# Routed feed-forward on one core: the tile list is ordered by a one-hot product and written from SyncE's queue; rows go ahead of results

## The chip, the cores and the metric

The kernel runs on one core of one Trainium2 chip. The metric is the device time of one execution in microseconds (us), as the median of several runs. Engines are named as in the profile: PE is TensorE's matmuls, PEld its weight loads, DVE is VectorE, ACT is ScalarE, POOL is GpSimd and SP is SyncE, whose queue issues most DMAs (SPq). PEclk is TensorE's granted clock as a share of full speed.

## The reference

The input is x of 16 sequences of 512 tokens with 512 features. A layer with a low-rank part is followed by a gelu; each token is routed to the 4 best of 16 blocks of a feed-forward network with hidden blocks of 128.

```python
z1 = einsum('bfi,bir->bfr', x, v[:, 0]) / 512
z = einsum('bfr,bor->bfo', z1, u[:, 0]) / 16
g = gelu(einsum('bfi,oi->bfo', x, W) + fc_bias + z + cond, exact)

prob = softmax(g @ w_router + b_router)          # 16 blocks
idx = top_k(prob, 4)
mask = (idx[:, :, None] == arange(16)).any(axis=1)
h = relu(einsum('nd,ebd->neb', g, w1b) + b1b)
y = einsum('neb,ebd,ne->nd', h, w2b, mask) + b2
out = x + y
```

## The kernel before, in words

**Slots.** The 8,192 tokens are 64 slots of 128, four to a batch (a batch is one of the 16 sequences; `NB` = 16, `SLOTS` = 64). Every engine runs a loop over slots `s` with `b, q = divmod(s, 4)`, and does in slot `s` its share of the layer of slot `s` and of what follows it. The gelu (L612, ACT) writes a slot's rows into a row buffer; there are three row buffers of four slots for the first six batches and two after, so from batch 6 on the gelu of slot `s` waits until the rows of slot `s` - 8 have landed in DRAM (semaphores `s_sc`). The router's logits, the choice of four blocks for each token and the place of each row are worked out once for a batch; DVE writes the row numbers at L878 (`ix`).

**Rows.** GpSimd's `place_rows` (L509 to L519) sends a slot's rows to the block they are routed to, into rings of rows in DRAM (`xg`), by four indirect DMAs (L516), one for each of the four choices. Behind each DMA stands a memset that serves as a pause (`rest`, L500).

**Tiles.** A tile is 512 rows of one block, later two halves of 256 of two blocks. There are 72 (`NTILE`), 49 of them full. Tile `j` runs in slot 30 + `j` (`LAG` = 30): SP loads its rows (`load_tile`, L337 to L365, two buffers `gr`), TensorE turns them (L1235), and does the first product (L1250, L1255) and, in the next slot, the second (L1283). ACT (L688) and DVE (L981) copy four results each to a result buffer, of which there are two up to tile 35, later three to five. GpSimd's `send` (L545) scatters a result to the place of its tokens in `yt`, in the slot behind. A result buffer is free again when its four sends have landed. Once all tiles are done, the four results of each token are added to x ("totals").

**The table.** Which rows a tile takes is told by `table` in DRAM, 128 rows of 8 numbers: the block, the first row of the ring, and the bounds. After each batch, up to 16 tiles may have become full, at most one for each block. TensorE's `positions(n)` (L1215, L1216) gives each block that has a new tile its row in the table; DVE's `tile_rows(n)` (L910 to L918) works out the row number (`tpos`) and the values (`tval`) in slot 4`n` + 8, in a chain of eight small operations; GpSimd's `place_tiles(n)` (L521 to L532) writes them by one indirect DMA of 16 rows (L528), with a memset of 512 columns behind it. Blocks without a new tile write to spare rows from 96 on. `load_tile(j)` reads its row of the table into a register of SP (L347) and waits for that table by `s_tb`.

**The order on GpSimd** is written out by hand in the loop of L554 to L570. In slots up to 32, and from 67 on, a slot's rows come first and then a tile's results; in slots 33 to 66 the results come first. `place_tiles(n)` stands at the end of slot 4`n` + 8, the last two at slots 69 and 72 (the table of half tiles).

Of the kernel before, what the change touches and what calls it, by code (L numbers as in the profile page):

```python
# [5 lines left out]
P = 128  # L6
NB = 16
# [30 lines left out]
REST_TABLE = 512  # L38
# [127 lines left out]
def adaln_ffn(nc, xT, xrow, fvT, fuT, cond, fc, wT, wrT, br, w1T, b1T, w2T, b2R, outT):  # L166
    with ExitStack() as ctx:
# [3 lines left out]
        def sem(name):  # L171
# [49 lines left out]
        tpos = sb("tpos", [NE, 1], I32)  # L221
# [27 lines left out]
        spare, ebase, cnt, fold, fnew, isnew, tover, tdif, twice, tsec, tnum, tskip = (  # L249
            small[:, n:n + 1] for n in range(12))  # L250
        lgT = fu[:, :]
# [23 lines left out]
        s_fv, s_fu, s_c, s_br, s_gb, s_ws, s_t0, s_tb, s_pad, s_b2 = (  # L275
            sem(n) for n in ("s_fv", "s_fu", "s_c", "s_br", "s_gb", "s_ws", "s_t0", "s_tb", "s_pad", "s_b2"))
# [9 lines left out]
        p_z, p_w, p_r, p_lt, p_rk, p_cnt, p_pos, p_tn, p_f1, p_y = (  # L286
            sem(n) for n in ("p_z", "p_w", "p_r", "p_lt", "p_rk", "p_cnt", "p_pos", "p_tn", "p_f1", "p_y"))
# [6 lines left out]
        v_sv, v_macc, v_ix, v_ta, v_tb, v_hl, v_w1, v_w2, v_p2, v_y, v_one, v_cnt, v_sum = (  # L294
            sem(n) for n in ("v_sv", "v_macc", "v_ix", "v_ta", "v_tb", "v_hl", "v_w1", "v_w2", "v_p2", "v_y", "v_one", "v_cnt", "v_sum"))
# [4 lines left out]
        def _(sp):  # L300
# [34 lines left out]
            r = [sp.alloc_register(f"r_sp{n}") for n in range(4)]  # L335

            def load_tile(j):  # L337
                b = unlocked_by(j)
                if j >= FULL:
                    sp.wait_ge(s_tb, 16 * (NB + 2))  # L340
                    b = NB - 1
                else:
                    sp.wait_ge(s_tb, 16 * (b + 1))
# [34 lines left out]
            for s in range(LAG + NTILE):  # L378
# [75 lines left out]
        def _(pool):  # L454
# [10 lines left out]
            for p, each, first in ((0, LRING, 0), (32, HALF, HALF), (64, 0, 1)):  # L465
# [7 lines left out]
            pool.iota(spare[:, :], [[0, 1]], base=96, channel_multiplier=1,  # L473
                      allow_small_or_imprecise_dtypes=True).then_inc(g_k, 1)
# [46 lines left out]
            def place_tiles(n):  # L521
                pool.wait_ge(v_tb, n + 1)
                if n == 0:
                    pool.wait_ge(s_t0, 16)
                else:
                    pool.wait_ge(s_tb, 16 * n)
                if n < NB:
                    pool.indirect_dma_start(out=table, out_offset=bass.IndirectOffsetOnAxis(ap=tpos[:, 0:1], axis=0),  # L528
                                            in_=tval[:, :, :].rearrange("e h f -> e (h f)"),
                                            in_offset=None).then_inc(s_tb, 16)  # L530
                    rest(4 * n + 8 if n < NB - 1 else SLOTS + 5, REST_TABLE)
                    return  # L532
                for h in range(2):
                    pool.indirect_dma_start(out=table.rearrange("r (h f) -> (r h) f", h=2),
                                            out_offset=bass.IndirectOffsetOnAxis(ap=thalf[:, h:h + 1], axis=0),
                                            in_=hval[:, h, :], in_offset=None).then_inc(s_tb, 16)
# [17 lines left out]
            for s in range(LAG + NTILE + 2):  # L554
                b, q = divmod(s, 4)
                j = s - LAG - 2
                first = s <= LAG + 2 or SLOTS + 3 <= s
# [7 lines left out]
                if q == 0 and 2 <= b <= NB:  # L565
                    place_tiles(b - 2)
                if s == 4 * (NB + 1) + 1:
                    place_tiles(NB - 1)
                if s == 4 * (NB + 1) + 4:
                    place_tiles(NB)  # L570
# [185 lines left out]
        def _(dve):  # L756
# [100 lines left out]
            def place(b):  # L857
# [3 lines left out]
                if b == 0:  # L861
                    dve.wait_ge(g_k, 11)
# [17 lines left out]
            def full_tiles(b):  # L880
# [3 lines left out]
                dve.wait_ge(v_cnt, b + 1)  # L884
                step(dve.tensor_scalar(cmp[:, :], thr[:, :], cnt[:, 0:1], None, ALU.is_le))
# [5 lines left out]
            def partial_tiles():  # L891

                step(dve.scalar_tensor_tensor(cnt[:, :], fold[:, :], -float(TILE), cnt[:, :], ALU.mult, ALU.add))
# [6 lines left out]
            def list_ends(n):  # L900

                if n == 0:
                    dve.wait_ge(g_k, 11)
                elif n < NB:
                    dve.wait_ge(s_tb, 16 * n)
# [4 lines left out]
            def tile_rows(n):  # L910

                dve.wait_ge(p_pos, n + 1)
                list_ends(n)
                step(dve.tensor_tensor(tdif[:, :], rps[0:NE, 452:453], spare[:, :], ALU.subtract))
                step(dve.scalar_tensor_tensor(tpos[:, :], tdif[:, :], isnew[:, 0:1], spare[:, :], ALU.mult, ALU.add))
                step(dve.tensor_tensor(tval[:, :, 1], tover[:, 0:1].broadcast_to([NE, 2]), hoff[:, :], ALU.add))
                step(dve.tensor_scalar(tval[:, :, 3], tover[:, 0:1].broadcast_to([NE, 2]), float(TILE - 1), None, ALU.add))
                dve.tensor_copy(fold[:, :], fnew[:, :]).then_inc(v_tb, 1)  # L918
                dve.wait_ge(v_tb, n + 1)

            def half_rows():

                dve.wait_ge(p_pos, NB + 1)
                list_ends(NB)
# [24 lines left out]
            def presplit_w2(e):  # L949
# [3 lines left out]
                if e == NE - 1:  # L953
                    dve.wait_ge(g_pace, 4 * SLOTS + 4 * (SLOTS + 5 - LAG) + NB)
# [84 lines left out]
            for s in range(LAG + NTILE + 1):  # L1039
# [30 lines left out]
                if s == 4 * (NB + 1) + 2:  # L1070
                    partial_tiles()
# [44 lines left out]
        def _(pe):  # L1116
# [50 lines left out]
            def router(s):  # L1167
# [42 lines left out]
            def positions(n):  # L1210
# [4 lines left out]
                pe.matmul(rps[0:NE, 452:453], ones[0:NE, 0:NE], tpair[:, 0:1], start=True, stop=False)  # L1215
# [154 lines left out]
```

## Time and profile before

| | us |
|---|---|
| median of 3 runs (lowest, highest) | 1194.65 (1190.51, 1197.63) |
| profiled execution | 1197.85 |
| its span | 1196.0 |
| busy: PE, DVE, POOL, ACT | 886.9, 833.1, 732.0, 582.9 |
| granted clock of TensorE, mean | 0.873 |

The profile comes from one execution, of which the span is the time from the first to the last recorded instruction. A row of a view says how long an engine was busy, or what ended its idle time: "idle before <- DMA" means that the wait ended when that DMA landed, "issue" that the engine waited for nothing that the profile shows. The durations of GpSimd's instructions leave out the time between them. The clock falls in the last part because TensorE does nothing there.

### The profile page before, as it was taken

How to read it: one execution, taken by the hardware profiler on the slowest of the kernel's cores; microseconds unless marked ns; L12 is line 12 of the kernel's file. 1: busy time of each engine (PE TensorE's matmuls, PEld its weight loads, DVE VectorE, ACT ScalarE, POOL GpSimd, SP SyncE). 2: the span in 40 equal slices, each digit the busy share in tenths (PEclk: the TensorE clock that was granted, in tenths of full speed). 3: DMA queues.
4: the chain of work that ended last, by engine and by line, in shares of the span. 5: the costliest groups of instructions: out<-in, count | busy, mean ns of one | idle time of the engine just before them, and what ended most of it. 6: DMA issues, size and time to landing. Idle time of an engine off the chain costs nothing.

```text
span 1196.0 us, 18508 instructions
## 1 busy us (share of the span) xinstructions
PE 886.9 (74%) x4924; PEld 696.9 (58%) x4924; DVE 833.1 (70%) x1964; ACT 582.9 (49%) x1061; POOL 732.0 (61%) x1072
## 2 busy tenths in 40 slices
PE   8998687999899899899989896899999960000000
PEld 6666565777686677677767674688888850000000
DVE  4453445667666677576757884777999849987777
ACT  5543445566565666576665664667666640000000
POOL 1588885888787888888878888555555550000000
PEclk9998797999899999999999898799999985555555
DMA  5797576788787878788877887678987669999999
GB/s 180 258 318 279 198 265 221 254 280 310 268 278 267 289 273 286 266 294 292 302 254 252 287 303 270 228 271 315 356 297 251 235 233 411 429 428 428 427 429 387
DMA packets 103238, 354.85 MB, mean 297 GB/s; under 512 B 29961, under 2 KB 29961, under 8 KB 92384
## 3 DMA queue, kind: packets, MB, share of 16 engines
q1 hardware_dynamic: 59104, 217.21, 52.6%
q0 software_dynamic: 43936, 136.37, 29.0%
q8 instruction: 41, 0.67, 0.2%
q14 instruction: 61, 0.50, 0.1%
q10 hardware_dynamic: 96, 0.10, 0.0%
HBM read 200.47 MB, written 169.65 MB: 309 GB/s over the span
## 4 chain that ended last, share of the span: by engine, by line
PE 56%; DMA 11%; DVE 11%; issue 7%; another core or an unknown queue 5%; ACT 4%; POOL 4%; ACTq 1%; DVEq 0%; SPq 0%; POOLq 0%
PE hid L1250 10%; PE lay L1142 10%; PE yps L1283 10%; DMA w2l<-yt 9%; PE trn L1235 8%; PE hid L1255 5%; DVE stx L997 3%; PE lay L1283 2%; PE hid L1128 2%; ACT gsb L629 2%; PE lay L1235 2%; PE trn L1163 2%; POOL yt L545 2%; DMA outT<-ys 2%
## 5 line engine op out<-in xcount | busy, mean ns | idle before, releaser
L545 POOL DMA_INDIRECT yt<-ys,ids x218 | 230.4, 1057 | 101.8 <-issue 46.4
L516 POOL DMA_INDIRECT xg<-grow,ix x224 | 225.7, 1008 | 89.7 <-DVE ix L878 54.1
L804 DVE TENSOR_TENSOR gsb<-trn,gsb 128x512 fp32r<-128x512 f32 x239 | 163.4, 689 | 161.0 <-ACT gsb L629 98.3
L1142 PE MATMUL lay<-w2l,xs 128*128 128x512 f32 x768 | 197.6, 408 | 0.0
L1235 PE MATMUL trn<-idf,gr 128*128 128x128 f32 x956 | 150.9, 282 | 34.3 <-issue 17.4
L1142 PEld LDWEIGHTS lay<-w2l,xs 128*128 128x128 f32 x768 | 147.4, 196 | 31.4 <-issue 0.2
L1235 PEld LDWEIGHTS trn<-idf,gr 128*128 128x128 f32 x956 | 118.2, 144 | 76.6 <-DVE gsb L804 27.4
L629 ACT ACTIVATE gsb<-trn 128x512 fp32r<-128x512 f32 x239 | 142.7, 597 | 32.4 <-PE trn L1235 22.7
L500 POOL MEMSET w2l<- 128x256 f32 (+1 forms) x428 | 148.2, 346 | 0.1
L1250 PE MATMUL hid<-gsb,w1c 128*128 128x512 f32 (+1 forms) x576 | 136.5, 381 | 8.3 <-ACT gsb L629 6.8
L657 ACT ACTIVATE hv<-hid,b1c 128x512 f32<-128x512 f32 (+1 forms) x94 | 52.7, 585 | 157.8 <-PE hid L1255 83.5
L1283 PE MATMUL yps<-w2c,hh 128*128 128x512 f32 x330 | 121.3, 449 | 4.4 <-ACT stx L688 2.0
L1250 PEld LDWEIGHTS hid<-gsb,w1c 128*128 128x128 f32 x576 | 97.4, 196 | 35.9 <-ACT gsb L629 20.0
L612 ACT ACTIVATE grow<-lay 128x512 f32<-128x512 f32 x56 | 33.5, 598 | 80.3 <-PE lay L1147 42.8
L1255 PE MATMUL hid<-gsb,w1c 128*128 128x512 f32 (+1 forms) x288 | 69.5, 365 | 0.0
L1283 PE MATMUL yps<-w2c,hl 128*128 128x512 f32 x165 | 67.3, 408 | 0.0
L981 DVE COPY ys<-yps 128x512 f32<-128x512 f32 x92 | 62.5, 682 | 1.5 <-PE yps L1283 1.4
L545 POOL DMA_INDIRECT yt<-stx,ids x40 | 43.2, 1081 | 28.0 <-issue 11.8
L688 ACT ACTIVATE ys<-yps 128x512 f32<-128x512 f32 x89 | 53.4, 600 | 6.7 <-PE yps L1283 4.9
L1255 PEld LDWEIGHTS hid<-gsb,w1c 128*128 128x128 f32 x288 | 51.4, 196 | 8.6
L1283 PEld LDWEIGHTS yps<-w2c,hh 128*128 128x128 f32 x330 | 51.5, 197 | 7.8 <-issue 4.0
L621 ACT ACTIVATE stx<-trn 128x512 f32<-128x512 f32 x64 | 38.2, 596 | 35.6 <-remote 22.6
(222 smaller groups left out, 1733.6 us busy)
## 6 DMA issues: line engine op xcount, KB each, us to landing
gr<-xg SPq DMA_DIRECT2D x49, 1056.0 KB
xs<-yt SPq DMA_DIRECT2D x16, 2048.0 KB, 19.5
w2l<-yt SPq DMA_DIRECT2D x15, 2048.0 KB, 19.6
gr<-xg SPq DMA_DIRECT2D x45, 528.0 KB
stx<-xT SPq DMA_DIRECT2D x64, 256.0 KB, 3.6
outT<-ys SPq DMA_DIRECT2D x31, 512.0 KB, 20.4
xg<-xrow SPq DMA_DIRECT2D x16, 528.0 KB
w2f<-xrow SPq DMA_DIRECT2D x16, 512.0 KB
```

The source lines that it names most:

```text
L500: pool.memset(idle, 0.0).then_inc(g_pace, 1)
L516: pool.indirect_dma_start(out=xg, out_offset=bass.IndirectOffsetOnAxis(ap=ix[:, row_buffer(b), q, k:k + 1], axis=0), in_=grows[row_buffer( ...
L545: pool.indirect_dma_start(out=yt, out_offset=bass.IndirectOffsetOnAxis(ap=ids[:, j % 8, c:c + 1], axis=0), in_=yss[result_buffer(j)][:, c, ...
L629: act.activation(gsb[:, :, HI, c * P:(c + 1) * P], turned[TURN_BANK[n]][:, :].rearrange("p (k t) -> p k t", k=KC), ACT.Copy).then_inc(a_tn, 1)
L688: act.activation(yss[result_buffer(j)][:, c, :], second_out[RESULT_BANK[4 * j + c]][:, :], ACT.Copy).then_inc(a_y, 1)
L804: dve.tensor_tensor(gsb[:, :, LO, c * P:(c + 1) * P], turned[TURN_BANK[n]][:, :].rearrange("p (k t) -> p k t", k=KC), gsb[:, :, HI, c * P: ...
L981: dve.tensor_copy(yss[result_buffer(j)][:, c, :], second_out[RESULT_BANK[4 * j + c]][:, :]).then_inc(v_y, 1)
L1142: pe.matmul(lay[s % 2][:, :], xs[:, b % 2, k, h, cols], wls[:, k, a, :], start=(k == 0 and a == HI and h == HI), stop=False)
L1235: last = pe.transpose(turned[TURN_BANK[n]][:, k * P:(k + 1) * P], gr[:, j % 2, c, k * P:(k + 1) * P], idf[:, :])
L1250: pe.matmul(hid[:, cols], w1x[h][:, a, k * P:(k + 1) * P], gsb[:, k, HI, cols], start=(h == 0 and k == 0 and a == HI), stop=False)
L1255: last = pe.matmul(hid[:, cols], w1x[h][:, HI, k * P:(k + 1) * P], gsb[:, k, LO, cols], start=False, stop=(h == len(parts) - 1 and k == KC ...
L1283: last = pe.matmul(second_out[RESULT_BANK[n]][:, :], hx[:, c * P:(c + 1) * P], w[a], start=(i == 0), stop=(i == 2))
```

## The change: what it does, and the diff

There are two parts.

The table. TensorE's `positions` now writes two products to two columns: the number of tiles so far and a block's place among the new tiles. DVE's `tile_rows` makes from the latter a matrix of 16 x 16 with a one where block and place meet (`onehot`); a new product of TensorE, `tile_list(n)`, puts block number and tile number in order of place, at the end of slot 4`n` + 9; a new piece of DVE, `tile_values(n)`, makes the table's rows of it in slot 4`n` + 10. The 16 rows are now contiguous, and SP writes them with one plain DMA from the first free row on (`store_tiles`, slot 4`n` + 10, behind `load_tile`), whose place it reads from SBUF into a register. Rows behind the last new tile are written over by the next batch's. GpSimd keeps the table of half tiles alone.

The order. In slots 33 to 66 GpSimd sends rows ahead of results, except in each fourth slot (`s % 4 == 3`).

```diff
+            def store_tiles(n):
+                sp.wait_ge(v_tab, n + 1)
...
+                sp.reg_load(r_tab, tbase[0:1, 0:1])
+                at = sp.snap(r_tab, min_val=0, max_val=P - NE)
+                sp.dma_start(table[bass.DynSlice(at, NE), :], tval[:, :, :].rearrange("e h f -> e (h f)")).then_inc(s_tb, 16)
...
                 if 2 <= j + 2 < NTILE:
                     load_tile(j + 2)
+                if q == 2 and 2 <= b <= NB + 1:
+                    store_tiles(b - 2)
...
-            def place_tiles(n):
...
-                    pool.indirect_dma_start(out=table, out_offset=bass.IndirectOffsetOnAxis(ap=tpos[:, 0:1], axis=0),
...
-                    rest(4 * n + 8 if n < NB - 1 else SLOTS + 5, REST_TABLE)
...
-                first = s <= LAG + 2 or SLOTS + 3 <= s
+                first = s <= LAG + 2 or SLOTS + 3 <= s or s % 4 != 3
                 if 0 <= s - 7 < SLOTS and first:
                     place_rows((s - 7) // 4, (s - 7) % 4)
...
-                if q == 0 and 2 <= b <= NB:
-                    place_tiles(b - 2)
...
             def tile_rows(n):
...
+                dve.tensor_copy(tbase[:, :], rps[0:NE, 452:453]).then_inc(v_k, 1)
...
+                dve.scalar_tensor_tensor(onehot, thr[:, :], tdif[:, 0:1], isnew[:, 0:1].broadcast_to([NE, NE]),
+                                         ALU.is_equal, ALU.mult).then_inc(v_k, 1)
...
+            def tile_values(n):
+                dve.wait_ge(p_tab, n + 1)
...
+                if q == 2 and 2 <= b <= NB:
+                    tile_values(b - 2)
...
+                if b > 1 and half == 1:
+                    pe.wait_ge(v_tab, b - 1)
...
+            def tile_list(n):
+                pe.wait_ge(v_tb, n + 1)
+                if n > 0:
+                    pe.wait_ge(v_tab, n)
+                if n < NB - 1:
+                    pe.wait_ge(v_lg, n + 2)
+                pe.matmul(rps[0:NE, 454:456], onehot, tpair[:, :], start=True, stop=True).then_inc(p_tab, 1)
...
                 if q == 1 and 2 <= b <= NB:
+                    tile_list(b - 2)
                     turn_logits(b - 1)
```

Three places show it in the order of instructions; what a row waits for stands in brackets. The first is GpSimd around slots 40 and 41 (`xg<-grow,ix` are rows, `yt<-ys,ids` results). Before, the end of slot 40's rows, the table, and slot 41's results:

```order
L500 MEMSET w2l 128x256 [waits g_pace]
L516 DMA xg<-grow,ix 102400x528
L500 MEMSET w2l 128x256 [waits g_pace]
L528 DMA table<-tval,tpos 128x8 [waits s_tb,v_tb]
L500 MEMSET w2l 128x512 [waits g_pace]
L545 DMA yt<-ys,ids 32768x512 [waits a_y]
L500 MEMSET w2l 128x256 [waits g_pace]
L545 DMA yt<-ys,ids 32768x512 [waits v_y]
```

Now, at the same place, the end of slot 40's results and the beginning of slot 41's rows:

```order
L548 DMA yt<-ys,ids 32768x512 [waits a_y]
L512 MEMSET w2l 128x256 [waits g_pace]
L548 DMA yt<-ys,ids 32768x512 [waits v_y]
L512 MEMSET w2l 128x256 [waits g_pace]
L528 DMA xg<-grow,ix 102400x528 [waits v_ix]
L512 MEMSET w2l 128x256 [waits g_pace]
L528 DMA xg<-grow,ix 102400x528
```

The table is gone, and the rows of slot 41 follow the results of slot 40, where before the results of slot 41 stood ahead of them.

The second is SP where a table is written, behind the load of a tile (`gr<-xg`, `tabi<-table`) and ahead of the load of x (`stx<-xT`):

```order
L374 DMA gr<-xg 128x2112
L376 DMA tabi<-table 128x8
L344 TENSOR_LOAD tbase [waits s_tb,v_tab]
L346 ISA
L347 DMA table<-tval 16x8
L304 DMA stx<-xT 128x512 [waits v_xl]
```

Before, the load of x followed on the tile's two DMAs:

```order
L362 DMA gr<-xg 128x2112
L364 DMA tabi<-table 128x8
L304 DMA stx<-xT 128x512 [waits v_xl]
L347 TENSOR_LOAD table [waits s_tb]
L362 DMA gr<-xg 128x2112
```

The third is TensorE at the end of slot 4`n` + 9, between a tile's second product and the turning of the next batch's logits; the row of L1254 is new, the others are as before:

```order
L1320 MATMUL yps<-w2c,hl 128x512
L1254 MATMUL rps<-tpair,cmp 16x2 [waits v_lg,v_tab,v_tb]
L1213 MATMUL rps<-sumk,fu 128x16 [waits g_s,v_lg]
L1213 MATMUL rps<-sumk,fu 128x16 x3
L1166 MATMUL lay<-w2l,xs 128x512 [waits a_gel]
```

## Rows read from the trace of the kernel before

**Rows 1.** The page's slices: busy tenths in 40 slices of 29.9 us.
```profile
POOL 1588885888787888888878888555555550000000
```

**Rows 2.** Stages B, C, E: us; busy PE, PEld, DVE, ACT, POOL; PEclk; DMA share; GB/s.
```profile
210.00:640.00 430.00, 403.19 (x2172) 311.88 (x2172) 286.56 (x810) 264.95 (x470) 360.68 (x534) 0.98 0.81 278
640.00:760.00 120.00, 96.45 (x470) 73.61 (x468) 86.77 (x221) 71.11 (x129) 101.69 (x153) 0.89 0.77 270
985.00:1196.00 211.00, 0.00 (x0) 0.00 (x0) 176.41 (x150) 0.00 (x0) 0.00 (x0) 0.50 0.99 418
```

**Rows 3.** The chain by line in 210:417 and 417:478, and one piece of the second.
```profile
by line: PE yps L1283 17.9%; PE lay L1142 16.3%; PE trn L1235 12.5%; PE hid L1250 10.6%; issue 8.1%; another core or an unknown queue 6.2%; PE hid L1255 5.3%; PE hid L1128 3.7%; PE trn L1163 3.3%; DVE gsb L804 2.7%; PE rps L1178 1.6%; PE la
by line: POOL yt L545 25.9%; POOL xg L516 24.8%; POOL w2l L500 17.2%; issue 14.8%; DMA xg<-grow,ix 10.5%; another core or an unknown queue 7.0%; POOL table L528 1.4%; ACT grow L612 1.0%; POOLq L545 0.6%; POOLq L514 0.3%; ACT stx L621 0.0%; 
468.62 6.41 DMA xg<-grow,ix
```

**Rows 4.** Gelus of B that waited for rows: waits (total, times, longest); timeline, the longest.
```profile
ACT grow L612 <- DMA xg<-grow,ix: 8.6, 4, 3.4
475.05 0.60 ACT L612 ACTIVATE grow<-lay 128x512 f32<-128x512 f32 x1 [3.45 <-DMA xg<-grow,ix]
```

**Rows 5.** Timeline of GpSimd: a table in A; a tile's results in B, and what follows.
```profile
183.45 0.86 POOL L528 DMA_INDIRECT table<-tval,tpos  x1 [0.17 <-issue]
184.31 0.54 POOL L500 MEMSET w2l<- 128x512 f32 x1
185.02 0.98 POOL L516 DMA_INDIRECT xg<-ys,ix  x1 [0.17 <-issue]
...
282.40 1.21 POOL L545 DMA_INDIRECT yt<-ys,ids  x1 [0.17 <-issue]
...
287.54 0.99 POOL L545 DMA_INDIRECT yt<-ys,ids  x1 [0.17 <-issue]
...
289.01 0.97 POOL L516 DMA_INDIRECT xg<-grow,ix  x1 [0.16 <-issue]
```

**Rows 6.** Groups of GpSimd's instructions in B: the table.
```profile
L528 POOL DMA_INDIRECT table<-tval,tpos x8 | 6.9, 858 | 1.3 <-issue 1.3
```

**Rows 7.** Timeline of GpSimd: the gap behind A.
```profile
208.70 1.16 POOL L516 DMA_INDIRECT xg<-grow,ix  x1 [12.14 <-DVE ix L878]
```

**Rows 8.** Timeline in C: the last indices; rows 60 begin; a table; rows 63 end.
```profile
676.16 0.36 DVE L878 TENSOR_SCALAR ix<-top 128x16 int32<-128x16 f32 x1
679.57 1.46 POOL L516 DMA_INDIRECT xg<-grow,ix  x1 [0.17 <-issue]
717.03 0.86 POOL L528 DMA_INDIRECT table<-tval,tpos  x1 [0.17 <-issue]
723.40 0.97 POOL L516 DMA_INDIRECT xg<-grow,ix  x1 [0.17 <-issue]
```

**Rows 9.** Waits in B (the fourth: in A); groups: a product in B, a small operation.
```profile
PE trn L1235 <- DVE gsb L804: 15.0, 11, 3.4
POOL yt L545 <- ACT ys L688: 19.2, 17, 3.1
SPq L304 <- DVE xs L782: 209.4, 22, 13.0
PE rps L1187 <- DVE fu L832: 9.5, 3, 4.1
L1215 PE MATMUL rps<-tpair,ones 16*16 16x1 bf16 x8 | 1.3, 166 | 0.0
L914 DVE TENSOR_TENSOR small<-rps,small 16x1 f32<-16x1 f32 x16 | 2.3, 146 | 0.5
```

**Rows 10.** Timeline: copies into a result buffer, and the last send of tile 33.
```profile
302.96 0.60 ACT L688 ACTIVATE ys<-yps 128x512 f32<-128x512 f32 x1
660.00 1.24 POOL L545 DMA_INDIRECT yt<-ys,ids  x1 [0.17 <-DMA tabi<-table]
668.74 0.59 ACT L688 ACTIVATE ys<-yps 128x512 f32<-128x512 f32 x1
```

More of the change, by code:

```diff
@@ L274, in adaln_ffn @@
         s_x = [sem(f"s_x_{n}") for n in range(4)]
[L275 to L276 removed]
+        s_fv, s_fu, s_c, s_br, s_gb, s_ws, s_t0, s_tb, s_pad, s_b2, s_th = (
+            sem(n) for n in ("s_fv", "s_fu", "s_c", "s_br", "s_gb", "s_ws", "s_t0", "s_tb", "s_pad", "s_b2", "s_th"))
         s_sc = [[sem(f"s_sc_{n}_{q}") for q in range(4)] for n in range(3)]
@@ L293, in adaln_ffn @@
                              "v_k", "v_sub", "v_keep", "v_ms"))
-        v_sv, v_macc, v_ix, v_ta, v_tb, v_hl, v_w1, v_w2, v_p2, v_y, v_one, v_cnt, v_sum = (
-            sem(n) for n in ("v_sv", "v_macc", "v_ix", "v_ta", "v_tb", "v_hl", "v_w1", "v_w2", "v_p2", "v_y", "v_one", "v_cnt", "v_sum"))
+        v_sv, v_macc, v_ix, v_ta, v_tb, v_hl, v_w1, v_w2, v_p2, v_y, v_one, v_cnt, v_sum, v_tab = (
+            sem(n) for n in ("v_sv", "v_macc", "v_ix", "v_ta", "v_tb", "v_hl", "v_w1", "v_w2", "v_p2", "v_y", "v_one", "v_cnt", "v_sum", "v_tab"))
         block = ctx.enter_context(nc.Block())
@@ L339, in load_tile @@
                 if j >= FULL:
-                    sp.wait_ge(s_tb, 16 * (NB + 2))
+                    sp.wait_ge(s_th, 32)
                     b = NB - 1
@@ L519, in place_rows, with place_halves @@
                     rest(4 * b + q + 7, REST)
[L521 to L532 removed]
+            def place_halves():
+                pool.wait_ge(v_tb, NB + 1)
+                pool.wait_ge(s_tb, 16 * NB)
                 for h in range(2):
@@ L912, in tile_rows @@
                 dve.wait_ge(p_pos, n + 1)
[L913 to L917, printed above, removed]
+                if n == 0:
+                    dve.wait_ge(g_k, 10)
+                else:
+                    dve.wait_ge(s_tb, 16 * n)
@@ new lines, in tile_rows @@
+                chain[0] += 1
+                dve.tensor_copy(tbase[:, :], rps[0:NE, 452:453]).then_inc(v_k, 1)
+                chain[0] += 1
+                dve.tensor_copy(tpair[:, 0:1], hval[:, 0, 0:1]).then_inc(v_k, 1)
+                chain[0] += 1
+                dve.tensor_scalar(tover[:, :], fold[:, :], RING - 0.5, -float(RING), ALU.is_gt, ALU.mult).then_inc(v_k, 1)
+                step(dve.tensor_scalar(tdif[:, :], rps[0:NE, 453:454], float(TILE), float(TILE), ALU.mult, ALU.add))
@@ L1214, in positions @@
                     pe.wait_ge(v_tb, n)
-                pe.matmul(rps[0:NE, 452:453], ones[0:NE, 0:NE], tpair[:, 0:1], start=True, stop=False)
-                pe.matmul(rps[0:NE, 452:453], upper[0:NE, 0:NE], tpair[:, 1:2], start=False,
+                last = n == NB
+                o = 452 if last else 453
+                pe.matmul(rps[0:NE, 452:453], ones[0:NE, 0:NE], tpair[:, 0:1], start=True, stop=not last)
+                pe.matmul(rps[0:NE, o:o + 1], upper[0:NE, 0:NE], tpair[:, 1:2], start=not last,
                           stop=True).then_inc(p_pos, 1)
+            def tile_list(n):
[5 more added lines that the diff above has]
+                pe.matmul(rps[0:NE, 454:456], onehot, tpair[:, :], start=True, stop=True).then_inc(p_tab, 1)
             r = [pe.alloc_register(f"r_pe{n}") for n in range(6)]
```

52 lines of the change are left out of this document (33 added, 19 removed).

## The prediction

> **What bounds the kernel now.** I read the page's slices first, then the stages, the chain, GpSimd's own rows, and last the waits of single instructions. The slices [rows 1] show five stages: GpSimd is busy from the second slice to about the twenty-fifth, then at half, and from slice 34 on only DMA and DVE work. I cut the span by them, and [rows 2] gives what the argument needs of the stages: A, 0 to 196 us (the layer alone; GpSimd sends rows); a gap of 14 us in which GpSimd does nearly nothing [rows 7]; B, 210 to 640 (layer and tiles together, GpSimd sends rows and results); C, 640 to 760 (tiles, with the last rows); D, 760 to 985 (tiles alone); E, 985 to 1196 (totals, DMA share 0.99). The change touches A, B and C. D and E keep their work and their order.
>
> In B, TensorE is busy 403.19 of 430 us at a granted clock of 0.98 of full speed (the level of 2.4 GHz), and GpSimd 360.68 [rows 2]. GpSimd's share understates it: ahead of each DMA lies about 0.16 us of issue that no busy time counts [rows 5]; with 534 / 2 = 267 pairs of a DMA and a memset in B that is another 43 us, 404 in all. So both engines are nearly full, and the busy shares can't say which of them ends a wait. The chain can [rows 3]: from 210 to 417 it is TensorE's lines, with no line of GpSimd among the large ones, and from 478 to 640 it reads the same way; from 417 to 478 it is GpSimd, one instruction behind the other, and it ends in the landing of rows, 6.41 us after their issue, for which a gelu had waited [rows 4]. GpSimd sets the time in B where a gelu has no free row buffer: four waits, 8.6 us in all, the longest 3.45 [rows 4]. In C, GpSimd runs through: from 679.57 to 724.37 us it sends rows 60 to 63 with three tiles' results between, and one table [rows 8].
>
> **The change part by part.**
> *GpSimd without the table.* One table costs it 183.45 to 185.02 us, 1.57 us from start to start [rows 5]: 0.86 of DMA, 0.54 of memset, the rest issue. Sixteen go: 25.1 us. Of the sixteen, six lie in A, eight in B [rows 6], two in C. By the recorded durations (0.86 + 0.54) it would be 16 x 1.40 = 22.4 us. The Trainium skill (Perfetto Trace Analysis, GPSIMD Engine Instruction) advises the start-to-start spacing and calls the reported spans of this engine unreliable; by it the sum's table term in C has 1.57 us to give, by the spans 1.40. The trace agrees with the spacing: the 0.17 us between is time in which the next DMA can't begin.
> - In A the 6 x 1.57 = 9.4 us are covered: GpSimd stands idle 12.14 us ahead of 208.70, waiting for the indices of the next batch, which DVE writes [rows 7]. It would stand idle 21.5 instead. Term 0. If that cover were gone, 9.4 us would be the gain's bound.
> - In B the 8 x 1.57 = 12.6 us count only where the chain is GpSimd's. That is one table between 417 and 478, and it ends in a wait that the next part removes as well. Term 0; the bounds are 0 and -12.6.
> - In C GpSimd begins rows 60 at 679.57, 3.05 us after their indices were written (676.16 + 0.36), and ends rows 63 at 724.37 (723.40 + 0.97), without a pause, with one table in between [rows 8]. Without tables it can begin up to 3.05 us sooner and needs 1.57 less: 0 to -4.6 us for the landing of rows 63, on which the load of the last full tiles waits. I take -3, since part of C is TensorE's, at a granted clock of 0.89 [rows 2].
>
> *Rows ahead of results.* A tile's four results take 282.40 to 289.01, about 6 us [rows 5], with DMA and memset each. In the new order rows of three slots out of four go about 6 us (and with the table, 7.6) sooner; those of the first slot of a batch keep their place behind the results, where they wait for their indices anyway. The four waits are those of the gelu of slots 37, 49, 51 and 55 (counted from the first gelu in the trace), for the rows of slots 29, 41, 43 and 47: none is the first of its batch, and the longest is 3.45 us, less than 6 [rows 4]. So all 8.6 us go, and I take them as time of TensorE, since the layer can't go on while its gelu is held: term -8.6. The bound above is TensorE's whole idle time in B, 430 - 403.19 = 26.8 us; below it is 0, if what waits next (DVE's gsb, 15.0 us in 11 waits of TensorE in B [rows 9]) ends as late. What is late next is TensorE itself.
>
> *Results behind rows.* Three of four tiles' results leave about 6 us later. In B the last send of tile 5 begins at 287.54 [rows 5] and the first copy into the same buffer at 302.96 [rows 10]: 15.4 us, of which a DMA in flight takes some 6.4 (the landing in rows 3). 15.4 - 6.4 - 6 leaves 3 us. Cost 0 in B, thinly. In C tile 33's last send begins at 660.00 and tile 35's copy at 668.74: 8.7 us, of which 6.4 is flight [rows 10]. Here 6 us of delay shows, up to 3.7 us, for tile 34 or 35, unless GpSimd is ahead by then. Taken as 0, bounded by +7.4 (two tiles).
>
> *TensorE.* Sixteen products of 16x16 by 16x2. The nearest rows are the two products of the positions, of which the row shows 166 ns [rows 9]: 16 x 0.16 = +2.6 us if none of it is hidden, which I take, since TensorE is the bound. Their wait for v_lg is that of the instruction behind them; the waits on v_tb and v_tab are one slot and three slots old.
>
> *DVE.* 64 more instructions net of 0.15 us [rows 9]: some 10 us of busy time over 16 batches, 0.6 us a batch. In B, DVE is busy 286.56 of 430 [rows 2]: hidden. In A three waits of TensorE on DVE's fu come to 9.5 us [rows 9], so some could show. Term 0, bounds 0 and +5 (half of it).
>
> *SyncE.* Sixteen register loads and DMAs behind load_tile. Queued behind each: the next load of x. Its queue waits 209.4 us in B for DVE's xs [rows 9] and this lies within it. The wait on v_tab holds nothing up: the load of x just ahead waits for an xs that DVE writes later in the same slot than the table. Term 0. The table is first read three slots after its write. What DVE's next tile_rows waits for (s_tb) is two slots old.
>
> **Sum**: -8.6 - 3 + 2.6 = -9.0 us. The profiled execution took 1197.85 us, so 1188.9 against it; it lies 3.2 us above the median of 1194.65, and against that the forecast is **1185.6 us**.
>
> **The rivals.**
> 1. *Nothing comes of it.* In B the DMA engines are busy 0.81 of the time [rows 2]; rows and results are the same bytes, sent in another order. If flight and not issue makes the gelu late (6.41 us of it in rows 3), the rows land sooner by less than 6 us, since results, rows and loads share the engines; and TensorE, at 94%, meets its next wait instead. Time 1194.65 + 2.6 - (0 to 4) = 1193 to 1197. Against it: rows issued 6 us sooner land sooner, and E shows that the engines can be at 0.99. The Trainium skill (DMA: Bandwidth & Descriptors, Rules for kernel authors) says that moving DMAs between issuing engines adds no bandwidth and only saves the time of issue; on that rule the table's part is worth its 1.57 us of issue and nothing else.
> 2. *More than the sum.* Both engines are nearly full, and delays pass from one to the other: GpSimd waits 19.2 us in B for ACT's results [rows 9], time that rows ahead of results would fill, and the eight tables free 12.6. If TensorE's idle time in B shrinks from 26.8 to 8 and C gains 4.6: -19 - 4.6 + 2.6 = -21, 1174. Against it: the chain is TensorE's but for the 61 us from 417 to 478 [rows 3].
> 3. *Slower: results too late.* There are two result buffers until tile 36. The point from which it decides is a slack under 6 us after the flight; B has some 9 (15.4 - 6.4), C 2.3 (8.7 - 6.4). If flights in the new order are longer, as rows then stand ahead of results in the same queue, by 3 us or more, three of four tiles in B lose up to 1 us, say half (34 x 0.75 x 0.5 = 12.8 us), and C loses 7.4, against gains of 8.6 and 3: 12.8 + 7.4 + 2.6 - 11.6 = +11, 1206; with half of B's loss +5, 1199. Forecast of this case: 1199 to 1206. Against it: no row of B shows a result copy that waits for a DMA.
> 4. *The change does less than it says*: the rows of each batch's first slot, and A, keep their order; it does not touch D and E. It is a part of case 1.
>
> **How the numbers follow.** A measurement of this kernel can tell about 0.5%, 6 us, from no change. The sum, -9, is not far beyond that; with the bounds of its terms (-17 to 0) it gives a gain over 6 us in some two thirds of its chance. Chances: the forecast 0.47, of which 0.38 over 6 us; case 2, 0.19; cases 1 and 4, 0.18; case 3, 0.16, of which 0.13 slower by over 6 us. Faster 0.38 + 0.19 = 0.57; slower 0.13; within it 0.30. The range leaves out the far part of case 2 (under 1170, some 0.06) and the worse part of case 3 (over 1202, some 0.10): 1170 to 1202.
>
> **What would show it.** In the profile after: no DMA wait at the gelu line in B (right), or still several us (the order's step is wrong). The idle time of GpSimd at 196 to 209 grows from 12.1 to about 21. TensorE's busy share of B rises from 0.94. The chain between 417 and 478 is TensorE's. Rows 63 end some 10 us earlier. If copies of results (the copy lines of ACT and DVE) show waits for the sends of yt, case 3 holds. The prediction is wrong if B is no shorter though the gelu waits are gone: then the buffers were not what held TensorE up.

## The result, and the profile after

The changed kernel takes **1216.98 us** in the median of ten runs (1204.98 to 1225.37), the kernel before, measured beside it, 1200.05 us (1190.51 to 1208.83): a ratio of 1.0123, 95% interval 1.0074 to 1.0173. By the ratio that is slower by 14.8 us, where 9.0 us of gain were forecast, and above the range. The profiled execution is a quick one of its kind, 1201.8 us (span 1200.0), 4 us above the one profiled before, so the two profiles show only part of the loss. Later comparisons have their own runs of the kernel before; on two of five occasions these took 1168 us and not 1197 to 1199, so that ratios, not times, are compared unless both kernels ran on the same occasion.

What the change was meant to do, it did. First the waits of single instructions after, from 210 to 640 (engine, line, what it waited for: total, times, longest):

```profile
POOL yt L548 <- ACT ys L687: 39.9, 14, 8.8
...
PE trn L1272 <- DVE gsb L803: 13.1, 14, 2.9
...
ACT grow L611 <- DMA xg<-grow,ix: 0.9, 1, 0.9
```

Of the gelu's 8.6 us of waits for rows [rows 4] one of 0.9 is left, and TensorE waits for DVE no longer than it did (15.0 in [rows 9]). GpSimd, however, now waits 39.9 us for ACT's results, where it waited 19.2 [rows 9]. Next the chain after, by line, from 417 to 478, where it had been GpSimd's [rows 3]:

```profile
by line: PE yps L1320 16.5%; PE lay L1166 16.4%; issue 13.5%; PE trn L1272 12.8%; PE hid L1287 12.8%; PE hid L1292 6.0%; PE trn L1187 3.6%; PE rps L1204 2.8%; DVE gsb L803 2.3%; PE rps L1213 1.6%; PE lay L1171 1.5%; DVE hl L986 1.1%; DVE xs
```

It is TensorE's now. Yet the stage got no shorter. Here is stage B after, with the columns of [rows 2], and C below it:

```profile
210.00:640.00 430.00, 407.62 (x2163) 309.66 (x2162) 285.26 (x835) 265.82 (x469) 344.94 (x514) 0.98 0.80 276
640.00:760.00 120.00, 97.55 (x498) 74.66 (x496) 89.02 (x233) 73.90 (x134) 100.77 (x149) 0.95 0.78 280
```

TensorE's busy time in B rose from 403.19 to 407.62 us, as the forecast said of its share (0.94 to 0.95). But it did 2163 instructions in it, eight of them the new products, where before it did 2172. A busier engine with no more work behind it is no progress: the same matmuls took longer, or stood longer in its queue. The last gelu shows that the stage ends no sooner. Before (ACT's timeline at the end of B):

```profile
634.57 0.60 ACT L612 ACTIVATE grow<-lay 128x512 f32<-128x512 f32 x1 [2.08 <-issue]
```

After:

```profile
635.00 0.60 ACT L611 ACTIVATE grow<-lay 128x512 f32<-128x512 f32 x1 [2.08 <-issue]
```

In C, GpSimd's timeline after has rows that answer to [rows 7, 8]: the gap behind A, the first rows of slot 60, and the last of slot 63.

```profile
206.04 1.16 POOL L528 DMA_INDIRECT xg<-grow,ix  x1 [7.64 <-DVE ix L877]
...
685.43 0.97 POOL L528 DMA_INDIRECT xg<-grow,ix  x1 [7.19 <-DVE ix L877]
...
728.12 1.92 POOL L528 DMA_INDIRECT xg<-grow,ix  x1 [0.17 <-issue]
```

The gap shrank to 7.64 us where 21 were expected, since part of GpSimd's idle time moved ahead of the batch before it: that batch now begins at 174.56 after a wait of 11.07 us for its indices, where it began at 171.75 without one, and all such waits up to 212 us rose from 51.1 to 57.7 us. Rows 60 now stand 7.19 us waiting for indices: these are written at 684.98, 8.8 us later than before, so the time saved by dropping the table is not used, and rows 63 begin their last DMA at 728.12, where it had been 723.40. TensorE is what comes late there: ahead of these indices it waits 2.32 us for DVE (until 652.51) and 3.66 us for ACT (until 667.51), and then does the eight products of L1287 in 3.76 us, where eight took 2.12 at 656.97.

### The profile page after: what moved, and what is told of

The parts are those of the page before. It is cut to its first block, busy times and chain, and to the rows that moved or that the text cites. A ratio compares the mean times of both kernels' runs of the same rounds, so it can differ in the third digit from the quotient of the medians.

```text
span 1200.0 us, 18682 instructions
## 1 busy us (share of the span) xinstructions
PE 887.3 (74%) x4940; PEld 691.7 (58%) x4940; DVE 833.0 (69%) x2028; ACT 586.5 (49%) x1061; POOL 709.1 (59%) x1039
## 4 chain that ended last, share of the span: by engine, by line
PE 51%; DVE 14%; DMA 12%; issue 12%; ACT 4%; another core or an unknown queue 3%; SPq 2%; ACTq 1%; POOL 1%; DVEq 0%; POOLq 0%
PE lay L1166 13%; DMA w2l<-yt 9%; PE yps L1320 8%; PE hid L1287 8%; PE trn L1272 7%; PE hid L1292 4%; DVE stx L1018 3%; PE hid L1152 2%; DVE gsb L803 2%; PE trn L1187 2%; ACT gsb L628 2%; DMA outT<-ys 2%; PE rps L1213 2%; PE lay L1171 2%
## 5 line engine op out<-in xcount | busy, mean ns | idle before, releaser
L1272 PEld LDWEIGHTS trn<-idf,gr 128*128 128x128 f32 x956 | 115.2, 142 | 75.5 <-DVE gsb L803 30.9
L1287 PE MATMUL hid<-gsb,w1c 128*128 128x512 f32 (+1 forms) x576 | 135.7, 379 | 18.2 <-issue 13.9
L512 POOL MEMSET w2l<- 128x256 f32 x412 | 139.5, 339 | 0.1
L1287 PEld LDWEIGHTS hid<-gsb,w1c 128*128 128x128 f32 x576 | 96.4, 194 | 45.2 <-issue 16.0
L656 ACT ACTIVATE hv<-hid,b1c 128x512 f32<-128x512 f32 (+1 forms) x94 | 52.7, 585 | 139.2 <-PE hid L1292 62.9
L1292 PE MATMUL hid<-gsb,w1c 128*128 128x512 f32 (+1 forms) x288 | 68.8, 361 | 0.0
L620 ACT ACTIVATE stx<-trn 128x512 f32<-128x512 f32 x64 | 38.2, 597 | 41.5 <-remote 19.7
L781 DVE TENSOR_TENSOR xs<-stx,xs 128x512 fp32r<-128x512 f32 x64 | 43.7, 687 | 19.9 <-ACT xs L584 12.4
L1292 PEld LDWEIGHTS hid<-gsb,w1c 128*128 128x128 f32 x288 | 50.7, 193 | 8.6
```

The source lines that it names most:

```text
L512: pool.memset(idle, 0.0).then_inc(g_pace, 1)
L1272: last = pe.transpose(turned[TURN_BANK[n]][:, k * P:(k + 1) * P], gr[:, j % 2, c, k * P:(k + 1) * P], idf[:, :])
L1287: pe.matmul(hid[:, cols], w1x[h][:, a, k * P:(k + 1) * P], gsb[:, k, HI, cols], start=(h == 0 and k == 0 and a == HI), stop=False)
L1292: last = pe.matmul(hid[:, cols], w1x[h][:, HI, k * P:(k + 1) * P], gsb[:, k, LO, cols], start=False, stop=(h == len(parts) - 1 and k == KC ...
```

## The experiments

The texts on record name theories by letters. T: the table's new path costs (TensorE's products, SyncE's DMAs). O and L: the new order costs, L with the loss growing with the number of slots whose rows go ahead. D: what costs are like pieces side by side, results behind results and rows behind rows. P and P2: what counts is GpSimd's pace, the spacing of its DMAs. Each kernel ran beside the kernel before. The table gathers them by occasion. The last two columns are summed from the waits of the profile between 210 and 640 us: ACT's and DVE's waits that end by no releaser that the trace shows ("remote" in its rows; only one core runs), and the gelu's waits for rows.

| run | kernel | before, us | ratio [95%] | remote | gelu |
|---|---|---|---|---|---|
| – | before, after (profiles above) | 1200.05 | 1.0123 [1.0074, 1.0173] | 36.7, 39.2 | 8.6, 0.9 |
| e1_order | order alone | 1168.30 | 0.9992 [0.9960, 1.0025] | 36.1 | 0.9 |
| e2_table | table alone | " | 0.9976 [0.9943, 1.0008] | 9.3 | 12.9 |
| e3_again | after | " | 0.9995 [0.9952, 1.0039] | 18.3 | 0 |
| e4_again | after | 1197.56 | 1.0098 [1.0050, 1.0146] | 49.1 | 0 |
| e5_order | order alone | " | 1.0111 [1.0066, 1.0157] | 49.1 | 0 |
| e6_table | table alone | " | 0.9918 [0.9872, 0.9965] | 13.5 | 6.8 |
| e7_short_rest | before, pause 64 | " | 1.0871 [1.0814, 1.0927] | 97.6 | 0 |
| e8_all_rows | before, rows ahead in every slot | 1199.15 | 1.0263 [1.0171, 1.0356] | 44.8 | 0 |
| e9_q0 | before, ahead in one of four | " | 1.0062 [1.0018, 1.0106] | 45.3 | 3.4 |
| e10_q12 | before, ahead in two of four | " | 1.0139 [1.0062, 1.0216] | 61.3 | 2.7 |
| e11_rest288 | table alone, pause 288 | " | 0.9830 [0.9751, 0.9910] | 11.8 | 13.8 |
| e12_after288 | after, pause 288 | 1196.69 | 0.9864 [0.9819, 0.9908] | 34.8 | 2.4 |
| e13_before288 | before, pause 288 | " | 0.9882 [0.9831, 0.9932] | 37.6 | 3.1 |
| e14_rest352 | table alone, pause 352 | " | 0.9722 [0.9685, 0.9760] | 0 | 85.1 |
| e15_table | table alone | " | 0.9961 [0.9925, 0.9997] | 20.0 | 8.7 |
| e16_after352 | after, pause 352 | 1168.26 | 0.9940 [0.9911, 0.9969] | 0 | 45.2 |
| e17_before352 | before, pause 352 | " | 1.0125 [1.0083, 1.0167] | 0 | 89.4 |
| e18_rest448 | table alone, pause 448 | " | 1.0218 [1.0174, 1.0261] | 0 | 104.3 |

**Which part costs: e1 to e6, e15.** "Order alone" is the kernel before with one line changed; "table alone" is after with the old line:

```diff
 # e1, e5: before
-                first = s <= LAG + 2 or SLOTS + 3 <= s
+                first = s <= LAG + 2 or SLOTS + 3 <= s or s % 4 != 3
 # e2, e6, e15: after
-                first = s <= LAG + 2 or SLOTS + 3 <= s or s % 4 != 3
+                first = s <= LAG + 2 or SLOTS + 3 <= s
```

> The kernel before with the new order on GpSimd alone (rows ahead of results in three of four slots of 33 to 66); the table stays with GpSimd. Theory O (the order costs: results that leave about 6 us later, or rows and results that collide in flight): the whole loss of the change is here, 1.010 to 1.018 of the kernel before. Theory T (the table's new path costs: TensorE's wait for the product, DVE's values ahead of the next xs, SyncE's write): no loss here, 0.99 to 1.003, and the gelu of stage B no longer waits for rows. Theory P (GpSimd, freed of 25 us, runs ahead and its transfers collide): little loss here, under 1.005, since GpSimd keeps its work.

> The changed kernel with the old order on GpSimd: results first in slots 33 to 66, the table on the new path. Theory T: the whole loss, 1.010 to 1.018. Theory O: no loss, 0.99 to 1.003. Theory P: most of the loss, 1.007 to 1.018, as GpSimd is freed of the table here too; T and P are then still to be told apart.

> The changed kernel once more, on the same chip as the two halves: 1.007 to 1.017 of the kernel before if the first comparison holds here. If the loss is TensorE's clock, the mean granted clock of its runs is lower than that of the kernel before, and time plus clock deficit do not add up to more than before; if it is waits, the time less the clock's deficit is some 15 us above that of the kernel before.

The first occasion told nothing of a loss: all three kernels are within 0.3% of before, and so is the change itself. It tells one thing all the same. The table alone keeps the old order and 12.9 us of gelu waits in six, and is no slower than the kernels without them. So the three ran again, on another chip.

> The changed kernel a third time, since it was 1.2% slower in the first comparison and no slower (0.9995) in the second, on another chip whose kernel before took 1168 us instead of 1200. Theory C (the chip decides): where the kernel before takes about 1195 us or more, the ratio is 1.007 to 1.017; where it takes about 1170, 0.995 to 1.004. Theory N (scatter between sets of runs, no real loss): 0.995 to 1.005 whatever the time of the kernel before.

> The new order alone once more, on the chip of this comparison. If the changed kernel is slower here: 1.007 or more by theory O (the order costs), under 1.003 by theory T (the table's path costs). If it isn't slower: 0.995 to 1.005.

> The table's new path alone once more, the old order kept. If the changed kernel is slower here: 1.007 or more by theory T, under 1.003 by theory O. If it isn't slower: 0.995 to 1.005, although the gelu of stage B waits for rows here (12.9 us in 6 waits at the last look).

> The table's new path, old order, pause of 256 columns, a third time, beside the three others on one chip: 0.987 to 0.997 where the kernel before takes about 1198, 0.994 to 1.001 where it takes 1168.

There the order alone costs 1.1% (13.3 us), the whole change 1.0%, and the table alone gains 0.8% and, on a third chip, 0.4% (9.8 and 4.7 us). T falls: the sixteen products and DMAs cost nothing that shows, and the loss is the order's. The parts don't add up: beside the table the order costs 1.8% (1208.84 against 1189.39 us, e4 and e6). The two profiles that follow exaggerate this, as e4's is its slowest execution (1218.38) and e6's one of its quickest (1182.12). Stage B in e4, which has it, with the columns as before:

```profile
210.00:640.00 430.00, 398.36 (x2060) 302.50 (x2059) 273.68 (x798) 254.69 (x448) 331.62 (x495) 0.95 0.77 265
```

And in e6, the table alone, on the same chip:

```profile
210.00:640.00 430.00, 410.17 (x2242) 313.37 (x2241) 295.81 (x865) 272.30 (x484) 353.44 (x530) 1.00 0.83 285
```

In the same 430 us, e4's TensorE does 2060 instructions and e6's 2242, at a mean granted clock of 0.95 against 1.00: e4 has stretches at the 1.2 GHz level, e6 none. By the rows the clock makes 0.05 x 430 = some 21 us of it (an estimate: time at full clock that is missing). What stands ahead of such a stretch in e4 is this (timelines of ACT and TensorE; the bracket is the idle time before, and what ended it):

```profile
458.00 0.60 ACT L611 ACTIVATE grow<-lay 128x512 f32<-128x512 f32 x1 [1.15 <-PE lay L1171]
461.69 0.60 ACT L620 ACTIVATE stx<-trn 128x512 f32<-128x512 f32 x1 [3.09 <-PE trn L1272]
464.00 0.69 ACT L656 ACTIVATE hv<-hid,b1c 128x512 f32<-128x512 f32 x1 [1.72 <-remote]
```

```profile
459.32 1.07 PE L1292 MATMUL hid<-gsb,w1c 128*128 128x512 f32 x4
460.23 0.60 PE L1272 MATMUL trn<-idf,gr 128*128 128x128 f32 x4
...
463.30 0.40 PE L1320 MATMUL yps<-w2c,hl 128*128 128x512 f32 x1
466.02 1.11 PE L1272 MATMUL trn<-idf,gr 128*128 128x128 f32 x4 [2.33 <-issue]
466.79 1.20 PE L1320 MATMUL yps<-w2c,hh 128*128 128x512 f32 x2
```

The products of L1292 are recorded as done at 460.39; the relu that waits for them (`hv`, L656) begins at 464.00, 3.6 us later, and the trace names no releaser. In between ACT did the copy of L620, itself after a wait of 3.09 us, and then stood idle for the last 1.72 us. TensorE's records have no gap around those products, up to 461.53, so the result came late although they show it as done. TensorE then has no instruction from 463.70 to 466.02; the granted clock is 0.71 from 464 to 466 and 0.50 behind that, and the next transposes take 1.11 us where they took 0.60. The Trainium skill (Perfetto Trace Analysis, Tensor Engine Instruction) says that the end of a matmul in the profile is computed from its size, not observed; this trace agrees, as ACT still waited, until 464.00, for a product recorded as done at 460.39. Such waits are the table's "remote" column: 49 us in e4 and e5, 13.5 in e6. Their sum does not measure the loss: e1 has 36.1 us and loses nothing, e8 and e9 have 44.8 and 45.3 us and lose 2.6% and 0.6%.

**How many slots: e8 to e10.** Again one line of the kernel before, with `first = True` (e8), `... or s % 4 == 0` (e9), `... or s % 4 in (1, 2)` (e10).

> The kernel before with rows ahead of results in every slot of 33 to 66, the fourth too. Rows and results then alternate strictly, as in the kernel before; no two slots' rows and no two tiles' results stand next to each other, but all results leave some 6 us later, and results of each fourth tile stand behind rows that wait for their indices. Theory L (late results or early rows cost): 1.010 or more, at least as bad as the order of the change, which was 1.011 where the kernel before took 1198. Theory D (the doubled pieces cost: two slots' rows, R0 and R1, and two tiles' results run together once in each batch): 1.000 to 1.004. On a chip where the kernel before takes about 1168 neither shows.

> The kernel before with rows ahead of results in slots with s % 4 == 0 alone: R0 and R1 run together once in each batch, and so do two tiles' results, as in the change; only R1 is early and only one tile of four late. Theory D: 1.008 or more, like the whole order. Theory L: a third of the order's loss, about 1.004. Half-clock time in 210 to 640 us should go with the time: some 0.75 us of time for each us of it, by the runs so far.

> The kernel before with rows ahead of results in slots with s % 4 equal to 1 or 2: R1 and R2 run together, R2 and R3 are early, and R0, which waits for its indices, stands alone as before. Theory D: 1.008 or more. Theory D0 (it is R0 and R1 together, right behind the choice of a batch, that costs): 1.000 to 1.004. Theory L: two thirds of the order's loss, about 1.007.

One slot in four costs 0.6%, two 1.4%, three (e5) 1.1%, four 2.6%. By their intervals four is clear of one and of three, and one, two and three overlap; so a loss that grows with the number (L) is borne out at its ends alone, and four has a cost that the others lack. From the waits of e8:

```profile
POOL xg L516 <- DVE ix L878: 48.4, 7, 13.4
```

With rows ahead in each batch's first slot, GpSimd waits 48.4 us for indices, up to 13.4 at a time. D can't be the whole: in e8 rows and results strictly alternate, with no like pieces side by side, and it is the slowest of the four. As e8 has that wait of its own, it doesn't show that like pieces cost nothing in the other three.

**GpSimd's pace: e7, e11 to e14.** The pause behind each of GpSimd's DMAs is made shorter or longer:

```diff
 # e7 (before)
-REST = 256
-REST_TABLE = 512
+REST = 64
+REST_TABLE = 64
 # e13 (before), e12 (after), e11 (table alone)
-REST = 256
+REST = 288
 # e14 (table alone)
-REST = 256
+REST = 352
```

> The kernel before with GpSimd's pauses cut: the memset behind each of its DMAs writes 64 columns instead of 256, and 64 instead of 512 behind the table. It takes some 0.2 us from each of 456 issues, 90 us of GpSimd's work in all, against the 25 us of the table. If GpSimd sets the time in B or C (my prediction's term for C, and case 2): 0.985 or less. If TensorE sets it: 0.995 to 1.005, with the idle time of GpSimd grown by what was saved.

Less to do for GpSimd, and the kernel is 8.7% slower. Stage B of e7:

```profile
210.00:640.00 430.00, 371.26 (x1911) 287.67 (x1910) 252.99 (x730) 235.87 (x419) 270.25 (x461) 0.94 0.71 245
```

And from its waits in B:

```profile
POOL yt L545 <- ACT ys L688: 94.7, 41, 4.8
...
ACT hv L657 <- remote: 72.4, 18, 5.6
```

The gelu never waits for rows; the DMA engines move less (245 GB/s, 278 in [rows 2]); TensorE's results are late, at L657 alone 72.4 us; and GpSimd waits for them. A row DMA follows the one ahead by 1.29 us here and by 1.46 in the kernel before.

> The table's new path alone with a memset of 288 columns instead of 256 as GpSimd's pause: some 0.04 us more for each of 440 issues, 18 us, less than the 25 us that the table gave back. Cutting the pauses cost 8.7%, so a longer pause may give something: 0.985 to 0.992 where the kernel before takes 1198, if the pace of GpSimd's transfers is what drops TensorE's clock; 0.99 to 1.00 if the pace is good enough as it is.

> The changed kernel, table and order, with GpSimd's pause at 288 columns instead of 256. Theory P2 (what costs is that GpSimd's transfers follow each other too closely; the order only makes it worse at the edge): the order's loss is gone or nearly, 0.98 to 0.992 where the kernel before takes about 1198. Theory L2 (the order costs by itself, whatever the pace): the order's 1 to 2% remain on top of what the longer pause gives, 0.993 to 1.005.

> The kernel before with the pause at 288 columns and nothing else: 15 us more of GpSimd's work, and the table still on it. If the pace alone makes the gain of the kernel with both (0.983): 0.983 to 0.993. If it needs the 25 us that the table gives back: 0.995 to 1.005, or slower.

> The table's new path, old order, with a pause of 352 columns: some 0.12 us more for each of 440 issues than with 256, 53 us, about 1 us a slot. If a still wider spacing helps: under 0.98. If GpSimd then sets the time: above 0.99, with row waits at the gelu of more than 30 us in stage B.

With 288 columns a row DMA follows by 1.48 us, 0.02 more, and the kernel before gains 1.2%. The change's loss is gone with it: after at 288 and before at 288 are 0.9864 and 0.9882, and their intervals overlap nearly whole. These two differ by the table as well, which alone gained 0.4 to 0.8% at 256, so a small loss by the order isn't excluded; the table alone at 288 had 0.9830, on another occasion. At 352 (1.54 us) the table alone is the fastest of its occasion, 1162.44 us, 2.8% under before. Its stage B, and one line of its waits there:

```profile
210.00:640.00 430.00, 413.85 (x2259) 320.33 (x2258) 305.18 (x900) 272.70 (x496) 385.86 (x538) 0.98 0.84 289
```

```profile
ACT grow L611 <- DMA xg<-grow,ix: 85.1, 21, 9.7
```

That kernel has ten times the waits that the forecast counted as TensorE's time, 85.1 us in 21, and not one "remote" wait. It ends B 40 us earlier than the change does (its last gelu is at 594.97). But nearly half of that (18.5 us, by the rows behind the gap) is won ahead of B, where GpSimd sends rows alone and no order was changed. The first 196 us of e14, and of e15, the same kernel at 256 columns on the same chip:

```profile
0.00:196.00 196.00, 177.78 (x1004) 132.98 (x1005) 113.96 (x446) 107.65 (x186) 144.42 (x233) 0.98 0.78 276
0.00:196.00 196.00, 165.17 (x896) 123.79 (x897) 94.58 (x406) 94.62 (x162) 131.35 (x222) 0.93 0.74 254
```

TensorE does 1004 instructions against 896, at a granted clock of 0.98 against 0.93. ACT and DVE have no "remote" wait there in e14, and 69.3 us of them in e15 (76.9 in the kernel before, in less than half of B's time). The rows behind the gap begin at 187.50 in e14 and at 203.15 in e15: 15.7 of the 28.9 us by which these two profiles differ. With e13 it is the same: these rows begin at 195.14, 13.6 us sooner than in the kernel before as profiled first [rows 7], and its whole profile is 11.3 us shorter. So what the pause changes does not need rows and results behind each other; it is there with rows alone.

**Too long a pause: e16 to e18.** The same edit, to 352 in after (e16) and before (e17), and to 448 in the table alone (e18).

> After with the pause behind each of GpSimd's DMAs at 352 columns in place of 256. If the order loses only because results follow rows too closely (pace), it comes out like the table alone at 352, 0.965 to 0.980. If the order has a cost of its own, it stays about 1.3% above that, 0.980 to 0.992.

> Before with the pause at 352 columns. If pace is all that counts, 0.970 to 0.982 (the table's path, still on GpSimd, gives back 0.4 to 0.8%). If GpSimd is by then the bound, as it still issues the table too, 0.985 to 1.00, with waits of the gelu for rows well over the 85 us that the table alone had at 352.

> The table alone with the pause at 448 columns. GpSimd then needs about 0.1 us more for each of some 540 DMAs than at 352, 27 us of it in the stage where layer and tiles run together: if GpSimd is the bound there by now, slower than at 352 by 15 to 30 us (0.985 to 1.00). If pace still wins, 0.960 to 0.975.

All three ratios lie above what was expected; this was an occasion on which before itself took 1168 us. Against each other they say this. None has a "remote" wait. The gelu's waits in e17, expected well over e14's 85 us, are 89.4. Before at 352 is bound by GpSimd; its chain from 210 to 640, by line:

```profile
by line: POOL xg L516 24.3%; POOL yt L545 22.9%; POOL w2l L500 19.5%; issue 9.7%; DMA tabi<-table 5.2%; DMA xg<-grow,ix 4.9%; PE yps L1283 1.4%; PE lay L1142 1.3%; PE hid L1250 1.3%; POOL table L528 1.3%; PE trn L1235 1.1%; ACT gsb L629 0.8
```

Two thirds of it are GpSimd's lines. At that pace the very change of this study pays: after takes 1161.34 us, before 1182.57, 21 us more on the same chip. The same chain of e16:

```profile
by line: PE lay L1166 11.7%; PE yps L1320 11.5%; PE hid L1287 9.1%; POOL yt L548 8.5%; issue 8.1%; PE trn L1272 7.7%; POOL xg L528 6.3%; POOL w2l L512 5.8%; DMA yt<-ys,ids 4.3%; PE hid L1292 4.3%; DMA xg<-grow,ix 3.1%; PE trn L1187 2.4%; AC
```

GpSimd's lines are down to a fifth. And 448 columns are too many even for the table alone (1193.09 us): GpSimd's three lines are over three quarters of its chain from 210 to 640. The best versions are the table alone and after, both at 352, at 1162.44 and 1161.34 us on two occasions on which before took 1196.69 and 1168.26; they beat the kernel before by 2.8% and 0.6%, and ran neither against each other nor beside after at 256.

## Why the prediction was wrong, by its own steps

- **Rows ahead of results, -8.6: this step failed.** Its first half held: the gelu waits went, by rows sent sooner. Its second half, "I take them as time of TensorE", did not. e2 and e14 carry 12.9 and 85.1 us of such waits and are not slower for it, and B ended no sooner without them: in the forecast's own words, "the buffers were not what held TensorE up". A wait at the gelu is not a wait of TensorE. During the longest of the four, which ended at 475.05 [rows 4], TensorE in the kernel before did this:

```profile
468.95 2.99 PE L1142 MATMUL lay<-w2l,xs 128*128 128x512 f32 x12
471.78 0.39 PE L1147 MATMUL lay<-w2l 98*128 98x512 f32 x1
472.50 0.64 PE L1178 MATMUL rps<-stx,wrz 128*32 128x256 f32 x8 [0.34 <-DVE lsub L864]
473.07 0.65 PE L1163 MATMUL trn<-idf,grow 128*128 128x128 f32 x4
473.66 0.17 PE L1208 MATMUL rps<-ones,macc 128*16 128x1 bf16 x1
473.76 2.11 PE L1250 MATMUL hid<-gsb,w1c 128*128 128x512 f32 x8
```

It went on with the router and with a tile's products, idle for 0.34 us, and that for DVE; in the other three waits it is not idle at all. The chain between 417 and 478 was read as 61 us that GpSimd sets, but the end of B did not move when it ceased to be GpSimd's.
- **Missing was a term for what GpSimd's rhythm does to TensorE.** The edit was priced only in waits that it takes away or adds. The order alone costs 1.1% (e5), about 13 us, on a kernel that is otherwise untouched. The whole change costs nothing that shows when the pause is 26 ns longer (e12 against e13; memsets of 342 and 368 ns), and a shorter pause alone costs 8.7% (e7). In the slow cases more of TensorE's results come late ("remote", 49 us in e5, 97.6 in e7, 36.7 in the kernel before) and its clock falls to the lower level for stretches (in B 0.97 in e5, 0.95 in e4, 0.94 in e7). That the late results make the loss is argued from this, not shown: their sum does not follow it.
- **Results behind rows, 0 (bound +7.4): held in B.** No copy of ACT or DVE in B waits for a send in the profile after (in e8 one does, 2.7 us). The third rival, slower at 1199 to 1206 by full result buffers, had the sign and not the mechanism. The bounds of the terms don't add up to the -17 to 0 that the prediction names: with every gain at 0, the costs reach 7.4 + 2.6 + 5 = +15.0 us. That this is about the size measured is chance, as none of the three shows.
- **C, -3: failed.** It supposed that GpSimd's own run decides when rows 63 leave. Their batch's indices came 8.8 us later, behind a late TensorE, so GpSimd stood waiting, and they left 4.7 us later.
- **The table, 0 in B (bounds 0 and -12.6): mis-sized.** Alone it gains 4.7 to 9.8 us (e15, e6), and nothing clear where before takes 1168 us (e2). Where GpSimd is the bound it may count for more; after against before at 352, 21 us, has it and the order together and doesn't separate them. The Trainium skill (DMA: Bandwidth & Descriptors, Rules for kernel authors) holds that moving DMAs to another engine saves time of issue and adds no bandwidth; the gain of 4.7 to 9.8 us lies within the 25.1 us of issue that went from GpSimd, so no run here speaks against it.
- **TensorE, +2.6: not seen.** The sixteen products take 0.17 us each as counted; the table alone is not slower for them. In A, TensorE stands at them:

```profile
PE rps L1254 <- issue: 7.2, 3, 6.4
PE rps L1254 <- DVE fu L831: 5.8, 2, 4.9
```

These 13.0 us took the place of 9.5 us at L1187 [rows 9], and A was no longer: the rows behind it begin at 206.04, and began at 208.70 [rows 7]. DVE and SyncE, at 0, showed no cost.
- **Rival 2**, by which rows ahead of results would fill GpSimd's wait for ACT's results, went the other way: that wait doubled, 19.2 to 39.9 us.

What stays open is the link itself: why TensorE delivers microseconds late, why that ends when DMAs follow each other some 80 ns later (1.46 and 1.54 us), and why rows ahead of results make more of it. The rows show that it does so and where; they name no releaser. Late loads of tiles and full result buffers do not explain it: in B of after and e4 the longest wait for a tile's loads is 1.4 us, and no copy waits for a send. Longer flights of the rows and sends are an open rival, as the traces hold no landing time for most of them. Also open is why before takes 1168 us on some occasions, on which the order at 256 columns costs nothing (e1, e3); one chip gave both 1199 and 1168. There the same kernel has fewer late results, in both stages: e1 has 43.7 us of "remote" waits in its first 196 us and 36.1 in B, e5 78.8 and 49.1.

## What to carry to other kernels

A wait in the profile is worth its length only if the engine that sets the time stands still for it; before a wait is priced, find the row in which the bounding engine itself waits, and ask what it did meanwhile. An engine that issues DMAs in bulk has a pace that can be too quick as well as too slow, so vary its pause in both directions before rearranging its order, and vary it again after: the same change cost 1% at 256 columns on two occasions and nothing on a third, nothing at 288, and gained 1.8% at 352. Ask also in which stage a gain lies, before it is credited to what was changed in another: half of what the pause of 352 won was won ahead of the stage that it was meant for. Where an effect is near 1%, compare on more than one occasion, and always against a run of the old kernel on the same one.

## What the runs showed of the hardware that was not expected

- Doing more made the kernel quicker: 32 columns more in each of GpSimd's pauses (recorded 342 and 368 ns) gave 1.2%, 96 columns more with the table moved 2.8%, while 192 fewer cost 8.7%.
- Three kernels at 352 columns and the one at 448 show no "remote" wait in B, nor in their first 196 us; every kernel at 288 or below has 9 to 98 us of them in B and 43 to 87 us in the first 196.
- TensorE's busy time does not tell its work: 407.62 us are 2163 instructions in after (granted clock 0.98), 410.17 us are 2242 in e6 (1.00), in stretches of equal length.
- The kernel before took 1168 us in the median of 29 and of 17 runs on two occasions, and 1197 to 1200 on the others.
